# Local attention's head sums reordered, and an attention-weighted sum in native fp32 without split operands

**Trace summary.** How to read it: one execution, slowest core, us unless ns; L and a number is a source line. 1 busy time by engine, 2 the same in 40 slices (tenths; PEclk the granted TensorE clock), 3 DMA queues, 4 the chain that set the end, 5 groups by cost and what they waited for, 6 DMA issues and landing times. The chain is left out here.

```text
span 1175.3 us, 14633 instructions
## 1 busy us (share of the span) xinstructions
PE 1054.9 (90%) x5022; PEld 767.7 (65%) x5022; DVE 823.0 (70%) x1310; ACT 363.0 (31%) x938; POOL 426.4 (36%) x262
## 2 busy tenths in 40 slices
PE   5777778778578999999999999999999689999998
PEld 1334444335356787888887888888787457777787
DVE  5888888858976876767676767677666466666423
ACT  3333433213212443334343333342434122111131
POOL 4566665646523433414334233333420012111121
PEclk9888888888789999999999999999999879999999
DMA  8000000000320110101111010110100011121001
GB/s 265 1 1 2 1 1 3 10 0 19 97 64 27 46 46 28 45 19 54 36 37 52 16 47 27 45 45 27 54 1 1 1 45 55 54 54 52 14 1 72
DMA packets 46125, 42.97 MB, mean 37 GB/s; under 512 B 7646, under 2 KB 35046, under 8 KB 46076
## 3 DMA queue, kind: packets, MB, share of 16 engines
q1 hardware_dynamic: 45356, 41.97, 11.5%
q10 hardware_dynamic: 720, 0.36, 0.1%
HBM read 40.22 MB, written 2.10 MB: 36 GB/s over the span
## 5 line engine op out<-in xcount | busy, mean ns | idle before, releaser
L1240 POOL TENSOR_TENSOR shared<-shared 128x512 f32<-128x512 f32 x64 | 82.6, 1291 | 198.0 <-DVE shared L1367 198.0
L1302 ACT ACTIVATE c_xn<-c_xn,c_mn 128x64 f32<-128x64 f32 x256 | 86.1, 337 | 144.2 <-DVE c_mn L1381 144.2
L761 PE MATMUL ps<-woh,oh 128*128 128x512 f32 x256 | 104.3, 407 | 6.7 <-DVE ol L1407 6.7
L1365 DVE TENSOR_TENSOR shared<-ps,cs 128x512 f32<-128x512 f32 x80 | 55.0, 687 | 73.7 <-PE ps L763 73.7
L761 PE MATMUL ps<-xh,wqh 128*128 128x512 f32 x256 | 106.2, 415 | 0.4 <-DVE shared L1367 0.4
L763 PE MATMUL ps<-woh,ol 128*128 128x512 f32 x256 | 101.9, 398 | 0.0
L549 DVE TENSOR_TENSOR r<-ps,vpad 128x512 f32<-128x512 f32 x128 | 81.8, 686 | 28.6 <-PE ps L638 27.8
L762 PE MATMUL ps<-wol,oh 128*128 128x512 f32 x256 | 101.7, 397 | 0.0
L762 PE MATMUL ps<-xl,wqh 128*128 128x512 f32 x256 | 100.1, 391 | 0.0
L763 PE MATMUL ps<-xh,wql 128*128 128x512 f32 x256 | 100.0, 391 | 0.0
L376 POOL TENSOR_TENSOR r<-r 128x1024 f32<-128x1024 f32 x32 | 77.0, 2408 | 53.9 <-DVE r L549 53.8
(11 more groups left out here) (187 smaller groups left out, 2534.5 us busy)
## 6 DMA issues: line engine op xcount, KB each, us to landing
stage<-in_wq SPq DMA_DIRECT2D x16, 512.0 KB, 3.7
stage<-in_wo SPq DMA_DIRECT2D x16, 512.0 KB, 3.3
qraw<-in_gate_qweight SPq DMA_DIRECT2D x40, 64.0 KB, 2.3
qraw<-in_up_qweight SPq DMA_DIRECT2D x40, 64.0 KB, 2.3
qraw<-in_down_qweight SPq DMA_DIRECT2D x10, 256.0 KB, 3.3
x<-in_x SPq DMA_DIRECT2D x8, 256.0 KB, 6.7
ctxt<-in_ctx SPq DMA_DIRECT2D x8, 256.0 KB, 6.8
stage<-in_wk SPq DMA_DIRECT2D x8, 256.0 KB, 2.6
```

Of the source, the lines that this page charges most:

```text
L761: pe.matmul(dst, lh, rh, start=(first and c == 0), stop=False)
L1240: pool.tensor_tensor(qT[:, h * TPH:(h + 1) * TPH, :, p - 1, :], turn(ra), turn(rb), ALU.add)\
L1302: act.activation(part, part, ACT.Exp, scale=-1.0, bias=mn[:, c % 2, u:u + 1], accum_out=sm[:, c % 2, u:u + 1]).then_inc(exp_ready, 1)
L1365: dve.tensor_tensor(A, bank, cs[:, 0, :].unsqueeze(1).broadcast_to([P, nb, C]), ALU.mult)
```

**Timings so far.**

| what | value |
|---|---|
| time, median of 3 runs | 1185.14 us (1182.88 to 1185.22) |
| the profiled execution's own time, its span | 1177.04 us, 1175.3 us |
| TensorE busy | 1054.9 us (90%) |
| VectorE busy | 823.0 us (70%) |
| ScalarE, GpSimd busy | 363.0 us (31%), 426.4 us (36%) |
| 120 to 180 us (local attention): TensorE, VectorE busy, granted clock | 46.22, 53.63 of 60 us, 0.83 |
| 480 to 600 us (rotary): TensorE, VectorE busy, granted clock | 120.00, 84.94 of 120 us, 1.00 |

**Task.**

```python
# local attention: 8 heads of 8 channels, window 16 (b folds to 4 x 64 channels x 512 positions here)
dots = jnp.einsum('bhdt,bhdtw->bhtw', qh, k_win) * scale
attn = jax.nn.softmax(dots, axis=-1)
out = jnp.einsum('bhtw,bhdtw->bhdt', attn, v_win)
...
# rotary cross-attention: 32 query heads, 8 key/value heads of 128
q = _apply_rope(q, curr_seq_pos)
k = _apply_rope(k, curr_seq_pos)
raw = jnp.einsum('bhqd,bhkd->bhqk', q, k) / scale
attn = jax.nn.softmax(masked, axis=-1)
out = jnp.einsum('bhqk,bhkd->bhqd', attn, v)
return out @ wo
```

**Change tried.** In the local attention the head sums of the first eight windows stand between the two halves of `turn_back`, so that all 16 spreads come behind both halves; the other two head sums follow the spreads 5 and 7 instead of 8 and 9. In the rotary attention the probabilities (`aT`, now two buffers) and the values (`v`) are kept in plain fp32, so that VectorE's two subtractions (`low_turned`, `low_values`) are gone, and the weighted sum is two native fp32 matmuls instead of six fp32r ones.

```diff
--- before.py
+++ after.py
@@ -292,7 +292,7 @@
         ORDER = [h + w + d for h in (0, HALFW) for w in range(0, GW, 2) for d in (0, 1, GW, GW + 1)]
         PARTS = WIN // GW
         PART_LAST = PARTS - 1
-        HEADS_AT = {5: (0, 0), 6: (0, 1), 8: (1, 0), 9: (1, 1)}
+        HEADS_AT = {5: 0, 7: 1}
         def products(eng, qv, i, part):
@@ -649,22 +649,24 @@
                     keys_values(s + 1)
                 if 1 <= s <= NT:
                     turn_back(i, 0)
+                    if s < NT:
+                        reduce_heads(s, 0, 0)
+                        reduce_heads(s, 0, 1)
+                    turn_back(i, 1)
                     if i == 0:
                         pe.wait_ge(spread_ready, 1)
-                    for n in range(3):
-                        spread_window(i, n)
-                    turn_back(i, 1)
-                    for n in range(3, WIN):
+                    for n in range(WIN):
                         spread_window(i, n)
                         if s < NT and n in HEADS_AT:
-                            reduce_heads(s, *HEADS_AT[n])
+                            reduce_heads(s, 1, HEADS_AT[n])
                         if n == 11 and s + 1 < NT:
                             queries(s + 1)
                         if n == 12 and s < NT:
                             scores_turned(s)
                 if s == 0:
-                    for n in sorted(HEADS_AT):
-                        reduce_heads(0, *HEADS_AT[n])
+                    for half in range(2):
+                        for e in range(2):
+                            reduce_heads(0, half, e)
                     queries(1)
                     scores_turned(0)
@@ -1149,16 +1151,14 @@
         woh = g["woh"] = sb("woh", [P, 2, GRP, D], F32R)
         wol = g["wol"] = sb("wol", [P, 2, GRP, D], F32R)
-        vh = sb("vh", [P, NT, DK], F32R)
-        vl = sb("vl", [P, NT, DK], F32R)
+        v = sb("v", [P, NT, DK])
         mask = sb("mask", [P, NT, BT * C])
         xn = sb("c_xn", [P, 2, D])
         s, pr = (xn[:, j, :].rearrange("p (b k) -> p b k", b=2) for j in range(2))
         mn = sb("c_mn", [P, 2, GROUPS])
         sm = sb("c_sm", [P, 2, GROUPS])
         rs = sb("c_rs", [P, 2, GROUPS])
-        ah = sb("ah", [P, KEYS], F32R)
-        al = sb("al", [P, KEYS], F32R)
+        aT = sb("aT", [P, 2, KEYS])
         oh = sb("oh", [P, 2, GRP * P], F32R)
         ol = sb("ol", [P, 2, GRP * P], F32R)
@@ -1173,7 +1173,7 @@
         vproj_done = sem("vproj_done")
         vT_ready = sem("vT_ready")
         vtr_done = sem("vtr_done")
-        vh_ready, vl_ready = sem("vh_ready"), sem("vl_ready")
+        v_ready = sem("v_ready")
         sc_done = sem("sc_done")
         masked = sem("masked")
         min_ready = sem("min_ready")
@@ -1181,7 +1181,7 @@
         rs_ready = sem("rs_ready")
         pr_ready = sem("pr_ready")
         aT_done = sem("aT_done")
-        ah_ready, al_ready = sem("ah_ready"), sem("al_ready")
+        aT_ready = sem("aT_ready")
         pv_done = sem("pv_done")
         oh_ready, ol_ready = sem("oh_ready"), sem("ol_ready")
         wo_done = sem("wo_done")
@@ -1291,9 +1291,9 @@
                 act.wait_ge(vtr_done, SLOTS2 * b + sl + 1)
                 if sl >= NHALF:
                     act.wait_ge(pv_done, step_number(b, TPH * (sl - 1)))
-                act.activation(vh[:, h * TPH:(h + 1) * TPH, :],
+                act.activation(v[:, h * TPH:(h + 1) * TPH, :],
                                ps[:, value_banks(b, sl)[1], :].rearrange("p (i d) -> p i d", i=TPH),
-                               ACT.Copy).then_inc(vh_ready, 1)
+                               ACT.Copy).then_inc(v_ready, 1)
             def exps(b, c):
                 act.wait_ge(min_ready, step_number(b, c) + 1)
@@ -1304,9 +1304,9 @@
             def turned(b, c):
                 act.wait_ge(aT_done, step_number(b, c) + 1)
-                if c >= 1:
-                    act.wait_ge(pv_done, step_number(b, c))
-                act.activation(ah[:, :], ps[:, TR, 0:KEYS], ACT.Copy).then_inc(ah_ready, 1)
+                if c >= 2:
+                    act.wait_ge(pv_done, step_number(b, c) - 1)
+                act.activation(aT[:, c % 2, :], ps[:, TR, 0:KEYS], ACT.Copy).then_inc(aT_ready, 1)
             def high_out(b, c):
                 act.wait_ge(pv_done, step_number(b, c) + 1)
@@ -1392,16 +1392,6 @@
                                   s[:, c % 2, :].rearrange("p (u k) -> p u k", u=GROUPS),
                                   rs[:, c % 2, :].unsqueeze(2).broadcast_to([P, GROUPS, C]), ALU.mult).then_inc(pr_ready, 1)
-            def low_values(b, sl):
-                i0 = sl % NHALF * TPH
-                dve.wait_ge(vh_ready, SLOTS2 * b + sl + 1)
-                dve.tensor_tensor(vl[:, i0:i0 + TPH, :], ps[:, value_banks(b, sl)[1], :].rearrange("p (i d) -> p i d", i=TPH),
-                                  vh[:, i0:i0 + TPH, :].bitcast(F32), ALU.subtract).then_inc(vl_ready, 1)
-
-            def low_turned(b, c):
-                dve.wait_ge(ah_ready, step_number(b, c) + 1)
-                dve.tensor_tensor(al[:, :], ps[:, TR, 0:KEYS], ah[:, :].bitcast(F32), ALU.subtract).then_inc(al_ready, 1)
-
             def low_out(b, c):
                 dve.wait_ge(oh_ready, step_number(b, c) + 1)
                 dve.tensor_tensor(by_batch(ol, c), weighted_sum, by_batch(oh, c).bitcast(F32), ALU.subtract).then_inc(ol_ready, 1)
@@ -1421,8 +1411,6 @@
                 early = last and c >= STEPS2 - TPH
                 if tile_exists(c - 3, last) and not (last and c > STEPS2 - TPH):
                     low_out(b, c - 3)
-                if tile_exists(c - 2, last):
-                    low_turned(b, c - 2)
                 if tile_exists(c, last):
                     minimum(b, c)
                 units = ROTARY_OF[j] if projecting(c, last) else ()
@@ -1436,8 +1424,6 @@
                     probabilities(b, c)
                 for p in units[1:]:
                     rotary(b, sl + 1, p)
-                if projecting(c, last) and j == 3:
-                    low_values(b, sl + 1)
             norm_rows(dve, g, n, xn, 0)
             norm_rows(dve, g, n, xn, 1)
@@ -1451,8 +1437,6 @@
             norm_low(dve, g, n, XT, NT - 1)
             for p in range(1, NROT):
                 rotary(0, 0, p)
-                if p == 2:
-                    low_values(0, 0)
             for c in range(HEAD):
                 step(0, c)
             with dve.Fori(0, PAIRS - 1) as b:
@@ -1474,7 +1458,7 @@
                 if p == 0 and sl >= 1:
                     pe.wait_ge(rope_a, count)
                 elif p == 1 and sl >= 1:
-                    pe.wait_ge(vl_ready, SLOTS2 * b + sl)
+                    pe.wait_ge(v_ready, SLOTS2 * b + sl)
                 elif p >= 2:
                     pe.wait_ge(rope_a, count + p - 1)
                 pieces = PIECES * (2 * b + sl // NHALF)
@@ -1524,7 +1508,7 @@
                 m = step_number(b, c)
                 pe.wait_ge(pr_ready, m + 1)
                 if c >= 1:
-                    pe.wait_ge(al_ready, m)
+                    pe.wait_ge(aT_ready, m)
                 dst = ps[:, TR, 0:KEYS]
                 for hp in range(HP):
                     last = pe.transpose(dst[:, hp * P:(hp + 1) * P], pr[:, c % 2, hp * P:(hp + 1) * P], ident[:, :])
@@ -1533,17 +1517,14 @@
             def weighted(b, c):
                 m, i = step_number(b, c), c % NT
-                pe.wait_ge(al_ready, m + 1)
+                pe.wait_ge(aT_ready, m + 1)
                 if c >= 1:
                     pe.wait_ge(ol_ready, m)
                 if c % TPH == 0:
-                    pe.wait_ge(vl_ready, SLOTS2 * b + c // TPH + 1)
-                passes = ((vh, ah), (vh, al), (vl, ah))
-                for u, (v, w) in enumerate(passes):
-                    for k in range(BT):
-                        rows = slice(k * C, (k + 1) * C)
-                        last = pe.matmul(ps[:, PV[k], 0:KEYS], v[rows, i, :], w[rows, :],
-                                         start=(u == 0), stop=(u == len(passes) - 1))
+                    pe.wait_ge(v_ready, SLOTS2 * b + c // TPH + 1)
+                for k in range(BT):
+                    rows = slice(k * C, (k + 1) * C)
+                    last = pe.matmul(ps[:, PV[k], 0:KEYS], v[rows, i, :], aT[rows, c % 2, :], start=True, stop=True)
                 last.then_inc(pv_done, 1)
             def project_out(b, c):
@@ -1606,7 +1587,6 @@
-
 def load_unit(sp, a, g, u):
     t, m = u // 3, u % 3
```

**Predicted.** The prediction took TensorE to bound the rotary attention and VectorE the local attention's loop. Its terms, 6 - 2 - 1 = +3 us, gave 1189 us, range 1173 to 1212.

**Outcome.** The edit cost 0.52% of the run time.

| kernel | median | lowest to highest | ratio to before |
|---|---|---|---|
| before | 1183.20 us | 1182.12 to 1185.22 | 1 |
| changed | 1189.72 us | 1188.56 to 1192.95 | 1.0052 (95% interval 1.0042 to 1.0062) |

A forecast was written before the change was run, and what follows sets the result against it.

The forecast's parts named there:

- VectorE's relief: Rotary attention: losing two subtractions is off the path except in the ramps; last steps without projections give back about 2 us.
- The slot of the weighted sum: Rotary attention, TensorE: native pairs side by side lengthen it from 0.55 to 0.65 us, 6 us over 64 steps.
- one after the other: Rotary weighted sum: native matmul pairs not overlapping would add 0.44 us more a step, 28 us in all; no separate chance.
- The local half: Local attention, bounded by VectorE: gain and later start leave near 0.1 us a tile, 1 us for eight.
- Its price: Local attention: head sums may run slow after TensorE's 5.6 us pause, so VectorE starts some 2 us later.
- Its gain: Local attention: with two of four head sums gone from among the spreads, VectorE waits 2 to 2.5 us less a tile.

**Why the time came out as forecast, and why the sum behind it did not hold.**

The main cause of the 6.5 us is the place of VectorE's code, which the prediction did not have. A place is the number of VectorE's instructions that stand ahead of a point in its program. With eight small VectorE writes at the start, so that the changed kernel's rotary loop stood eight places later, it took 1183.13 us in place of 1189.72, as long as the kernel before. That the prediction's 1189 us met the measured 1189.72 is thus luck, and not its sum borne out: it added +6 us for the weighted sum, -2 for the last steps and -1 for the local attention, and took 1189 us, 3.9 over the 1185.14 then known for the kernel before, where the measured step is 6.5 from 1183.20. What these terms measured comes to about nothing together, and a term that it lacked, stops of VectorE at the turns of its loop, is nearly the whole difference.

1. **The missing term, 6.6 us.** Without the two subtractions VectorE's loop over the rotary steps is shorter, 263 places of code instead of 289, and begins at place 572 instead of 577, counted over the traces with the sequencer's instructions. The traces of both kernels show loads of VectorE's code when it stands near places 575, 703, 831 and 959, so borders lie every 128 places, close to those. The removal took five instructions out ahead of the loop, and its first ones slid ahead of a border while its last ones stayed behind another: places 572 to 834 lie in four pieces, where the longer loop of before, 577 to 865, lies in three. From 480 to 800 us 12 pieces were then loaded on the queue of these loads in place of 2, and at the two turns VectorE stood idle for 3.3 and 3.5 us and TensorE 2.4 and 2.7 us behind it. That it is the place, and neither the shorter loop nor VectorE's relief, was shown both ways: the shorter loop moved by eight places (580 to 842, three pieces) has no stop, and the kernel before with its loop moved by 123 places (700 to 988, four pieces) has two and takes 1193.51 us. The exact place of the border is inferred from the loads, not seen. The Trainium skill (Runtime: NRT & Kernel Launch, section Instruction fetch mechanics) says that a taken branch whose target lies outside the window held must wait for a fetch; the 3.2 to 3.6 us of "issue" at the turns agree. The same section has blocks of 16 KiB; the pieces loaded here are 8 KB each (12 packets, 0.10 MB), and the measurement decides.

2. **The slot of the weighted sum: right.** The prediction let two native fp32 matmuls on separate row halves run side by side, 0.65 us for the slot and 0.10 us more a step, 6 us in all. The trace has 0.63 us, with the two halves' first instructions starting within 0.01 us of each other, and 35.78 us in place of 35.40 for four steps, which is 5.3 us over the 56 intervals of that kind. Its rival, one after the other, would have added 0.44 us a step. The Trainium skill (TensorE: Matmul & The Clock Gate, section Why this matters for your kernels) states that small-K matmuls in distinct row groups run at the same time; the trace agrees.

3. **VectorE's relief is off the path except in the ramps: about right in size, not in its reason.** Foretold were 2 us, given back by the last steps, which have no projections and wait on the chain through VectorE. With the code eight places later, and so without stops, the rotary stretch is 2.9 us longer than before where the steps cost 5.3, so 2.4 us come back: 0.3 in the first interval, 0.6 in the first step without projections, 1.5 behind the last weighted sum. The first two are gone when the subtractions and the waits on them are put back, so they come from the shorter chain. The 1.5 us also came in the kernel before with its code moved, and with the subtractions put back, so the relief does not explain them. They go with the granted clock: from the last weighted sum to the next stage it is 0.79 in the kernel before (11.3 us) and 0.95 in the changed one with its code moved (9.8 us). What lowers it there is open.

4. **The local half: right in its two sides, mis-sized.** Its price was foretold as a start some 2 us later, for head sums that run slow behind TensorE's pause. It is 2.34 us, and the two calls take 3.64 us, at a granted clock of 0.50, where one took 1.06 among the spreads. Its gain was put at 2 to 2.5 us a tile; in the steady tiles VectorE's waits among its multiplications fell from about 3 us a tile to 1.0. That cancels, as foretold, but the last tiles gained: with the local half alone the kernel took 1181.09 us against 1183.26, 2.2 us less in place of 1. The gain stands in the sixth and seventh tile, from 29.6 to 27.8 us and from 26.4 to 25.6 between the turnings that begin a tile, and the eighth gives 0.5 us or more of it back. In the sixth, VectorE's waits among its multiplications were longer than in the steady tiles, 4.4 us, and fell to 1.0 as there, so that more was gained than the later start costs. Why they were longer there before is left open.

The pieces about add up: 5.3 for the steps, -2.4 around them, -2.2 for the local half make 0.7 us; the changed kernel with its loop eight places later measured 0.1 us under before. The stops add 6.6 in the medians; in the one profile of the changed kernel they cost 8.3, with the granted clock falling behind the second, and in that of the rotary half alone 5.2, without a fall. One difference is explained in part: putting the subtractions back takes the stops away but leaves 3.9 us more than moving the loop does. The rotary stretch explains 0.8 of it (551.3 against 550.4 us), and its profile has 2.8 us more from the rotary attention's end to the last product stage (177.0 against 174.2 us). There the granted clock is lower: 0.63 in the first 30 us, against 0.73 with the loop moved. The kernel before with its code moved by 123 places has the same 0.63 and 2.9 us more than before from there to its end. Why the clock is lower in these two is open.

**What to carry to other kernels.**

A loop of the program has a place in an engine's code, and a change that only removes instructions ahead of it or in it can put it across one border more. So read the rows "issue" and the instruction queue at every turn of a loop, before and after, and try a handful of harmless instructions ahead of it: here eight of them were worth 6.6 us, more than the 2.9 us that the native weighted sum costs in the rotary attention or the 2.2 us that the new order gains in the local one. And a forecast that meets the time has still to be summed again from the trace, since a term that was left out can stand in for terms that cancel.

**What the runs showed of the hardware.**

- VectorE's code was loaded in pieces of 8 KB, 128 places apart. A loop over three pieces ran its later rounds without a load of VectorE's code; a loop over four had five loads from one turn to the next (700 to 778 us in the changed kernel) and stopped VectorE for 3.2 to 3.6 us at the turn.
- Two native fp32 matmuls of 256 columns on separate row halves took 0.63 us from the first start to the next product, only 0.08 more than six fp32r ones.
- Of the six stops of TensorE at the turns, three of 2.4 us were followed by no fall of the granted clock (the interval 2.6 to 2.7 us longer), and three of 2.6 to 2.7 us by a fall to half, 1.2 GHz (products every 0.43 us in place of 0.23, the interval 4.2 to 5.3 us longer).
- From the last weighted sum to the next stage the kernel before took 11.3 us at a granted clock of 0.79, and with its code moved by 123 places 9.8 us at 0.90.
